# The skip term as diagonal matmuls, and one buffer for the expert bias

**Profiler page.** The page is one execution under the profiler, slowest core; times in us unless marked ns, Lnnn a source line. Parts: engine busy times, 40 slices in busy tenths (PEclk is TensorE's granted clock), DMA queues, the critical chain, the costliest instruction groups (busy, mean ns, idle before and its releaser), DMA issues. The chain is left out here.

```text
span 571.6 us, 6995 instructions
## 1 busy us (share of the span) xinstructions
PE 450.6 (79%) x2176; PEld 331.1 (58%) x2176; DVE 484.6 (85%) x462; ACT 360.6 (63%) x796; POOL 443.7 (78%) x229
## 2 busy tenths in 40 slices
PE   3979998699789699979796588798893635686874
PEld 2746865465556467555555465667673525574752
DVE  4756889979898789989899699999899959998982
ACT  1335748567767466667975776767975738775540
POOL 1105658989687369798968799998789999999991
PEclk9986699799998999999998699999797877887998
DMA  8669002365337873336008500030015221000011
GB/s 279 245 251 329 3 0 111 140 242 182 123 110 250 279 288 123 128 130 232 28 19 297 183 21 0 0 87 7 1 56 184 75 74 56 0 2 18 2 55 37
DMA packets 21477, 66.39 MB, mean 116 GB/s; under 512 B 2784, under 2 KB 3040, under 8 KB 19264
## 3 DMA queue, kind: packets, MB, share of 16 engines
q1 hardware_dynamic: 18336, 57.02, 28.6%
q0 software_dynamic: 2256, 8.13, 4.0%
q10 hardware_dynamic: 848, 0.79, 0.4%
HBM read 53.74 MB, written 12.19 MB: 115 GB/s over the span
## 5 line engine op out<-in xcount | busy, mean ns | idle before, releaser
L489 POOL TENSOR_TENSOR st<-st,cb 128x1024 f32<-128x1024 f32 x128 | 300.6, 2361 | 69.6 <-DVE st L749 50.4
L749 DVE TENSOR_TENSOR_SCAN st<-dA,st 128x1024 f32<-128x1024 f32 x128 | 290.0, 2278 | 10.6 <-ACT dA L576 9.8
L576 ACT ACTIVATE dA<-dl,ch 128x255 f32<-128x255 f32 x512 | 211.9, 464 | 61.7 <-DVE st L749 60.2
L934 PE MATMUL yp<-cst,st 128*128 128x128 f32 x1024 | 142.5, 296 | 7.3 <-POOL st L489 7.1
L934 PEld LDWEIGHTS yp<-cst,st 128*128 128x128 f32 x1024 | 131.8, 156 | 16.0 <-POOL st L489 9.5
L738 DVE TENSOR_TENSOR st<-wp,bb 128x1024 f32<-128x1024 f32 x96 | 115.4, 1203 | 29.2 <-issue 25.3
L480 POOL TENSOR_TENSOR st<-wsb,bb 128x1024 f32<-128x1024 f32 x32 | 75.4, 2355 | 0.0
L931 PE MATMUL mp<-shared,yd 128*128 128x256 f32 (+1 forms) x224 | 63.6, 439 | 10.9 <-ACT yd L661 5.3
L931 PE MATMUL mp<-xnt,wu 128*128 128x256 f32 x256 | 63.8, 408 | 4.6 <-DVE yr L907 3.5
L934 PE MATMUL yp<-cst,ud 128*128 128x128 f32 x64 | 14.8, 318 | 66.2 <-DVE ygt L902 66.2
L931 PE MATMUL mp<-wg,xnt 128*128 128x512 f32 x128 | 63.0, 639 | 2.9 <-DVE yr L907 1.2
(11 more groups left out here) (96 smaller groups left out, 376.4 us busy)
## 6 DMA issues: line engine op xcount, KB each, us to landing
shared<-in_exp_w SPq DMA_DIRECT2D x15, 1024.0 KB, 5.2
bb<-bc_by_state SPq DMA_DIRECT2D x16, 512.0 KB, 5.0
cb<-bc_by_state SPq DMA_DIRECT2D x16, 512.0 KB, 6.0
tokens_by_expert<-xr POOLq DMA_DIRECT2D x1, 3840.0 KB, 13.5
xg<-tokens_by_expert SPq DMA_DIRECT2D x15, 256.0 KB, 5.2
ebr<-in_exp_b SPq DMA_DIRECT2D x15, 256.0 KB, 5.5
expert_rows<-yr SPq DMA_DIRECT2D x15, 256.0 KB, 2.0
shared<-in_x SPq DMA_DIRECT2D x8, 256.0 KB, 8.3
```

The costliest lines, as they stand in the source:

```text
L489: nc.gpsimd.tensor_tensor(st[:, q % R_STATE, :], st[:, q % R_STATE, :], cb[:, c * CW:(c + 1) * CW], ALU.mult).then_inc(cm_done, 1)
L576: last = nc.scalar.activation(dA[q % 2][:, n * STEPS + 1:(n + 1) * STEPS], dl[:, i % R_DELTA, 1:STEPS], ACT.Exp, scale=ch[:, j, at:at + 1])
L749: nc.vector.tensor_tensor_scan(st[:, q % R_STATE, :], dA[q % 2][:, :], st[:, q % R_STATE, :], 0.0, ALU.mult, ALU.add).then_inc(scan_done, 1)
L934: return nc.tensor.matmul(o, src, ident, is_transpose=True, start=start, stop=stop, skip_group_check=True)
```

**Starting point.**

| | before |
|---|---|
| median of 3 runs | 571.84 us |
| the profiled execution | 573.39 us, its span 571.6 us |
| busy TensorE (matmuls) | 450.6 us, 79% |
| busy VectorE | 484.6 us, 85% |
| busy ScalarE | 360.6 us, 63% |
| busy GpSimd | 443.7 us, 78% |
| mean granted TensorE clock | 0.904 |

**Reference program.**

```python
xn = layernorm(x)
u, gate = split(xn @ W_in.T)                     # 1024 channels each
u = silu(causal_conv4(u) + conv_b)
dt, B, C = split(u @ Wx.T);  rmsnorm of each
delta = softplus(dt @ Wdt.T + dt_bias)
# for each step t, per channel d and state n:
state = exp(delta * A) * state + (delta * u) * B
y_t = sum_n(state * C)
y = y + u * D_param                              # the skip term
s = (y * silu(gate)) @ W_out.T
j = argmax(softmax(xn @ gate_w.T + gate_b))      # per token
g = silu(xn @ expert_w[j].T + expert_b[j])
out = x + s * g
```

**Change tried.** ScalarE no longer forms D*u for each unit. Before the first convolution it scales the identity once by the eight columns of D, which gives eight diagonal matrices of 128 by 128. TensorE opens the sum of a unit with matmuls of u by such a matrix, in place of transposes of `ud`. The convolution's copy into the ring of u now waits for the first sum of the unit that used the buffer, where it waited for the product. The expert bias, loaded for each expert tile to all partitions, has one buffer in place of two and a semaphore of its own; its load is issued after the add of the tile before, ahead of the load of weights for the tile after next, and the expert matmul waits for the weights alone, the add for the bias.

```diff
-        ud = sb("ud", [P, 2, STEPS])
+        skip = sb("skip", [P, JT, P])
...
-        ebr = sb("ebr", [P, 2, HID])
+        ebr = sb("ebr", [P, HID])
...
+        l_eb = sem("l_eb")
...
                 sp.dma_start(ew[:, s, :, :], exp_w[bass.ds(e, 1), :, :, :].rearrange("o p k h -> (o p) k h")).then_inc(l_e[s], 16)
-                sp.dma_start(ebr[:, s, :], exp_b[bass.ds(e, 1), :].broadcast_to([P, HID])).then_inc(l_e[s], 16)
+
+            def load_expert_bias(k):
+                if k:
+                    sp.wait_ge(freed["E"], k)
+                e = sp.value_load(ek[0:1, k:k + 1], min_val=0, max_val=EXPERTS - 1)
+                sp.dma_start(ebr[:, :], exp_b[bass.ds(e, 1), :].broadcast_to([P, HID])).then_inc(l_eb, 16)
...
                             load_expert_weights(k)
+                            if k == 0:
+                                load_expert_bias(0)
...
                         store_expert_tile(t[1])
+                        if t[1] + 1 < ETILES:
+                            load_expert_bias(t[1] + 1)
                         if t[1] + 2 < ETILES:
                             load_expert_weights(t[1] + 2)
...
-            def skip(i):
-
-                act.wait_ge(silu_u, i // 2 + 1)
-                if i >= 2:
-                    act.wait_ge(nsum_done, CH * (i - 2) + 1)
-                j = i % JT
-                nc.scalar.activation(ud[:, i % 2, :], ur[:, i % R_U, :], ACT.Copy,
-                                     scale=ch[:, j, V_D:V_D + 1]).then_inc(ud_done, 1)
+            def skip_diagonals():
+
+                act.wait_ge(l_cst, 16)
+                for j in range(JT):
+                    last = nc.scalar.activation(skip[:, j, :], ident, ACT.Copy, scale=ch[:, j, V_D:V_D + 1])
+                last.then_inc(skip_done, 1)
...
                     if q == 0:
                         exps(0)
-                        skip(0)
                     if q + 1 < CHUNKS:
                         exps(q + 1)
-                        if (q + 1) % CH == 0:
-                            skip((q + 1) // CH)
...
+                    if t == ("UA", 0):
+                        skip_diagonals()
...
-                            act.wait_ge(ud_done, 2 * before + 2)
+                            act.wait_ge(nsum_done, CH * (2 * before + 1) + 1)
...
+                        dve.wait_ge(l_eb, 16 * (n + 1))
-                        nc.vector.tensor_tensor(yr[:, :], m[:, 0:HID], ebr[:, n % 2, :],
+                        nc.vector.tensor_tensor(yr[:, :], m[:, 0:HID], ebr[:, :],
                                                 ALU.add).then_inc(freed["E"], 1)
...
-                    pe.wait_ge(ud_done, i + 1)
+                    pe.wait_ge(skip_done, 1)
+                    pe.wait_ge(silu_u, i // 2 + 1)
...
                     for tt in range(TB):
-                        flip(ysum[:, tt, :], ud[:, i % 2, tt * P:(tt + 1) * P], start=(tt == 0), stop=False)
+                        mm(ysum[:, tt, :], ur[:, i % R_U, tt * P:(tt + 1) * P], skip[:, i % JT, :], tt == 0, False)
...
-                        pe.wait_ge(l_e[n % 2], 32 * (n // 2 + 1))
+                        pe.wait_ge(l_e[n % 2], 16 * (n // 2 + 1))
```

More of the change, by code:

```diff
@@ L320, in ssm_moe_program @@
         ua_done, tap_done = sem("ua_done"), sem("tap_done")
-        silu_u, silu_g, silu_f, ud_done = sem("silu_u"), sem("silu_g"), sem("silu_f"), sem("ud_done")
+        silu_u, silu_g, silu_f, skip_done = sem("silu_u"), sem("silu_g"), sem("silu_f"), sem("skip_done")
         sq_done, ms_done = sem("sq_done"), sem("ms_done")
```

**Estimate beforehand.** The prediction took VectorE and GpSimd (scans, products with B and C) to bound the long middle; ScalarE's relief -1, TensorE's matmuls +0.3 and the bias +2 summed to +1.3 us, so 573.1 us, in a range from 569.5 to 576.5.

**Effect.** The kernel needs nearly the same time, 0.47% more.

The changed kernel is a little slower: 575.19 us median of 15 runs against 572.43 us for 15 runs of the kernel before, a ratio of 1.0047 with a 95% interval of 1.0031 to 1.0062, that is 2.7 us. The profiled execution took 575.32 us, with a span of 573.5 us.

A forecast was written before the change was run, and what follows sets the result against it.

The forecast's parts named there:

- a slight lean to slower: Chances for the whole kernel: faster by over 0.3% 0.25, within 0.3% 0.37, slower by over 0.3% 0.38.
- the largest term, the bias: Expert tiles' adds: with one buffer the load starts after the preceding add; wait 2.5 us at one pair, 2 us passed on.
- ScalarE's relief: ScalarE, 32 products of about 0.5 us gone: at most 3 us off the path, taken as 1 us faster.
- six waits of the scans for exponentials: Scans waiting for ScalarE, 9.8 us in all: one product off each wait gives at most 3 us.
- TensorE's matmuls: Each unit's sum: two float32 matmuls replace two transposes, at most 0.25 us more per unit, 8 us in all; counted 0.3 us.
- TensorE has idle time there: At each unit's sum: idle time and the next product's slack absorb nearly all of the 8 us, leaving 0.3 us.
- the one pair of expert tiles that follow within a chunk: Add at 197.34 us: next bias load issued near 194.5 to 195 us, lands near 200, so 2.5 us of wait.
- most tiles, two chunks apart or more: Most expert tiles: the spacing covers the bias load's landing of 5.5 us, so no wait.
- the load of C: On SyncE behind the pair's add; GpSimd already waited 11.38 us for it, so most of 2.5 us passes on: 2 us.
- The forecast's strongest way to the other side: Bias ahead of weights lands in 3 us, in time, and all six scan waits shorten: 569.1 us; faster by over 0.3%, chance 0.25.
- The other half of that way: Scans' waits for exponentials: ScalarE's relief shortens all six, part of the way to 569.1 us.

**Why the prediction was right, and where its terms were off.**

The forecast was 573.1 us, 1.3 us above the 571.84 us known then, with a slight lean to slower. Measured were 575.19 us, 2.7 us above before (ratio 1.0047). Sign and range held; the sum came out at half the size, and its route for the main term was wrong. The sign is in part luck: the largest term, the bias, was sized by a route that the runs refute, and two terms set too low for the loss outweighed one set too high.

**The main cause.** The loss has two parts of like size. One is the expert bias in a single buffer: its load starts only after the preceding tile's add, and VectorE waits for it at two places, 1.68 and 1.89 us. With the diagonal matmuls replaced by transposes of u, so that only the single buffer and ScalarE's relief are left of the change, the kernel was 1.3 us slower than before (1.0023, interval 1.0005 to 1.0040); the relief alone was worth nothing, so this is the bias. The other part is TensorE's work: the changed kernel with its matmuls was another 1.2 us slower than that one (give or take 0.7 us). Each part put into the kernel before by itself cost less and was not clear of nothing: the bias 0.9 us (1.0016, interval 0.9997 to 1.0035), the matmuls 0.6 us (1.0010, 0.9989 to 1.0031). So the shares are rough; that both can count is borne out by larger doses: a bias loaded behind the weights cost 8.1 us, and six matmuls per unit in place of two 2.5 us.

**ScalarE's relief, forecast -1 us: nothing measured.** With ScalarE's products gone and TensorE's work as before, the ratio was 0.9998 (0.9977 to 1.0020). The step that failed took six waits of the scans for exponentials as if each held one of these products. The waits were 9.8 us before, 9.7 us in the changed kernel and 7.8 us with the relief alone. The two largest, 7.5 us of the 9.8, came after ScalarE itself had stood waiting for TensorE (7.66 us before one of them), so less work on ScalarE could not shorten them by its own length. 12.5 us off an engine's busy time were worth nothing that 12 runs could show.

**TensorE's matmuls, forecast +0.3 us: +0.6 us alone, +1.2 us within the change.** The price was sized well: four records of a unit took 0.68 us where two transposes took 0.38 us, 0.3 us more against 0.25 us forecast. What failed is the step from price to cost: "TensorE has idle time there" rests on the whole span (79% busy), and the share is 94% from 200 to 255 us, beside the expert tiles, and 83% in the 50 us after. With six matmuls per unit 1.8 us were lost in those 50 us, where an add of an expert tile began to wait for TensorE. Where the two matmuls of the change cost their 1.2 us is not shown: from unit 8 to unit 27, of 32, the traces of before and after keep a constant distance within 0.07 us, and in the stretches where they do not, traces of one kernel differ as much.

**The bias, forecast +2 us: about +1 us, by another route.** The wait at the one pair of expert tiles that follow within a chunk came nearly as forecast, 1.89 us at 197.93 us, against 2.5 us. But the add had waited 0.76 us there for the store before, so VectorE lost 1.1 us. The forecast took most tiles, two chunks apart or more, to leave the load time to land; at one of them, two chunks after its predecessor, the load was issued 2.7 us after the add, took 6.2 us to land, and the add waited 1.68 us. The forecast then passed the delay of the pair on through SyncE to the load of C (the factor of GpSimd's products) for which GpSimd waited 11.38 us. That step failed: this load was issued at 195.62 us, ahead of the add, as it was before (195.41 us), and the wait was 10.80 us after the change. Only the next load of C stands behind that add; it was issued 1.2 us later, and the wait that it ended grew from 1.76 to 2.16 us. Nor did the long wait bound anything: with the loads of C two chunks earlier it vanished, and the kernel before became slower (1.0022), with GpSimd waiting 20.8 us for scans instead. In that schedule, with those waits for C gone, the change still cost 3 us or a little more, and the adds waited 4.7 us for the bias.

**What the close pair is worth stays open.** With the seventh expert tile one chunk earlier, so that no two follow within one chunk, the changed kernel took 0.9984 of the time before (0.9967 to 1.0001), 3.6 us less than the change. That is more than the bias cost in either comparison above. As the move also shifts a load of 1 MB, and was not tried on the kernel before, it may have gained something that has nothing to do with the bias.

**The forecast's strongest way to the other side** had the bias landing in 3 us because it stands ahead of the weights. It did land faster, in 3.5 us at the median (5.5 us before), but at the close pair it was issued 1.1 us after the store, landed in 4.0 us, and was late by 1.9 us at that add. The other half of that way, shorter scan waits, did not come.

**What to carry to other kernels.**

Before a busy engine's relief is counted, ask what that engine itself waited for ahead of each wait for it: here 12.5 us less of ScalarE's busy time were worth nothing that could be measured, and before the largest waits for it ScalarE had stood waiting for TensorE. The room on an engine is read from the stage in which the new work falls: TensorE at 79% over the span was at 94% and 83% in two stretches beside the expert tiles. A second buffer can be taken away for nothing only if the load has time at every pair of uses, not at the median one: a load that landed in 3.5 us at the median was late at two of fourteen, once because the uses were close and once because it was issued late and took 6.2 us.

**What the runs showed of the hardware.**

One kernel's executions spread over about 4 us (570.64 to 575.01 us in 29 runs of the kernel before on one chip), and much of it can go with TensorE's clock, though no run sets the clock alone. In one trace of the kernel with only the matmuls of the change it stood at 0.50 (1.2 GHz) from 40 to 50 us, after 5 us in which TensorE was busy for 1.83 us; in another trace of the same kernel it was 0.61 and 0.70, the same four matmuls took 1.10 us in place of 2.04 us, and this trace was 3.5 us ahead by the end of the first unit. The Trainium skill ("TensorE: Matmul & The Clock Gate", section "What's actually happening") says that the clock has two states only, and that the moment of a change depends on chance as well as on the work; values between in these rows are means over a stretch, and traces of one kernel that differ in the start by 0.7 us and more agree with the second point.

A long wait that ends on a DMA was not a bound: with the loads of C issued earlier GpSimd's 11.4 us wait for C turned into waits for VectorE, and the kernel before took 1.3 us longer (1.0022).
